# Attention: the order of VectorE's work within a group of heads, and who copies the transposed outputs

## The chip, the cores and the metric

One core of a Trainium2 chip runs the whole kernel. The metric is the device time of one execution in microseconds (us); the time of a kernel is the median of its runs. Engines are called as in the profile: PE (TensorE), its weight loads (PEld), DVE (VectorE), ACT (ScalarE), POOL (GpSimd), SP (SyncE, which only issues DMAs here).

## The reference

Two layers, each attention-like and then feed-forward, on 16 sequences of 256 tokens of width 128, with residual additions. The change touches the first part alone, causal attention with 16 heads of width 8:

```python
q = jnp.einsum('bthc,oc->btho', xh, Wq) * scale
k = jnp.einsum('bthc,oc->btho', xh, Wk) * scale
v = jnp.einsum('bthc,oc->btho', xh, Wv)
scores = jnp.einsum('bihc,bjhc->bhij', q, k)
scores = jnp.where(j > i, -jnp.inf, scores)
attn = jax.nn.softmax(scores, axis=-1)
y = jnp.einsum('bhij,bjhc->bihc', attn, v).reshape(b, t, d)
return y @ Wu.T + bu
```

The other three parts (a mixture of experts, a delta-rule attention, a feed-forward layer with quantized weights and inputs) follow in order and are as they were.

## The kernel before

The program runs in stages: a layer norm, attention, and then the three other parts. In the attention stage each engine has its own list of instructions, written out by hand, and works through it strictly in order; semaphores join the lists. All loops are unrolled: 16 sequences `b`, in each four groups `g` of four heads, so 64 groups `n = 4b + g`. Heads of a group are handled as two pairs, (0, 1) and (2, 3), each head with a PSUM bank of its own (2 to 5).

For one group the work goes through the engines like this.

- TensorE projects queries and keys (`project_qk`, L476) into bank 1, one sequence ahead. ScalarE takes a signed copy (`split`, L664 and L665), and VectorE adds the other part (`join`, L758 and L760), which gives `qs` and `ks`. The bank is free for the next projection when the join is done (`qk_ready`).
- TensorE computes scores of a group (L487) two groups ahead of their use, to find each row's maximum. VectorE reduces them, head by head (`maxima`, L766), combines two halves (`tops`, L773), GpSimd lays the maxima out as columns (L717 to L721), TensorE transposes these (`turn_max`, L508), and VectorE puts them into the queries (`with_max`, L778).
- TensorE then computes the transposed scores with the maximum already subtracted (L498, L501), ScalarE exponentiates (`exponents`, L671), GpSimd zeroes the future (L729), TensorE multiplies with the values (`outputs`, L521 and L525), and ScalarE stores the sums (`store_outputs`, L678).

A group has two bursts on TensorE (`burst`, s = 0 and s = 1). The first computes the transposed scores of pair (2, 3) of the group and the scores of pair (0, 1) two groups ahead; the second has the pairs the other way round. Each begins with masks (L481) into the banks that the exponentials have left, and waits for the maxima of the banks that it overwrites (`max_done`); the first also waits for `with_max` of its group. Between the two stand the outputs of the group before and `turn_max`. After the second stand `project_qk` of the next sequence, which waits for the join of the same phase (`qk_ready`, n + 4), in group 0 `project_v` (L463) and in group 2 `turn_v` (L469), both of which wait for `with_max` (`qm_ready`, n + 2), and then a piece of the end of the sequence before: in groups 0 and 1 the transposes of its outputs (L535), in group 2 of its divided outputs (`turn_y`, L541), in group 3 the product with Wu (`unify`, L549).

VectorE has the matching pieces, called the tail here: in group 0 the residual addition and its statistics for the sequence two before (`add`, L797 and L127), in groups 1 and 2 the division by the softmax sum (`divide`, L784 and L785), in group 3 the copy of the transposed outputs to SBUF (`store_y`, L791). The first sequence has no tail, the second no addition. In the last one nothing is projected and only group 0 has a join.

VectorE's list for a group was: tops, join, maxima of pair (0, 1), with_max, tail, maxima of pair (2, 3). ScalarE's: exponentials of pair (2, 3), in groups 0 and 2 `store_outputs`, exponentials of pair (0, 1), split, and in groups 0 and 2 a copy of v (L652, L657).

Of the kernel before, what the change touches and what calls it, by code (L numbers as in the profile page):

```python
# [12 lines left out]
ACT = mybir.ActivationFunctionType  # L13
# [3 lines left out]
B, T, D = 16, 256, 128  # L17
# [4 lines left out]
G = 4  # L22
# [77 lines left out]
def build(nc, t):  # L100
    ctx = ExitStack()
    with ctx:
# [4 lines left out]
        bank = [ctx.enter_context(nc.psum_tensor(f"bank{i}", [P, 512], F32)) for i in range(8)]  # L107
# [7 lines left out]
        def col(k):  # L115
            return const[:, C_COL + k:C_COL + k + 1]
# [178 lines left out]
        with s:  # L295
# [121 lines left out]
            ynT = sba("ynT", [P, T])  # L417
# [9 lines left out]
            A_BANK, U_BANK, Y_BANK = 2, 6, 7  # L427
# [14 lines left out]
            def b_after(b, first):  # L442

                return not isinstance(b, int) or b >= first

            with nc.Block() as block:
# [201 lines left out]
                @block.scalar  # L648
                def _(act):
                    def store_v(b):  # L650
                        act.wait_ge(v_full, b + 1)
                        act.activation(vT[:, :], bank[0][:, 0:T], ACT.Identity).then_inc(vt_ready, 1)  # L652

                    def store_va(b, par):
                        act.wait_ge(vt_full, b + 1)
                        after(act, p_used, (b - 1) * G)
                        act.activation(va[:, par, :, :, 0:DH],  # L657
                                       bank[0][:, 0:2 * D].rearrange("p (u h c) -> p u h c", u=2, h=H),
                                       ACT.Identity).then_inc(va_ready, 1)

                    def split(n, g):
                        act.wait_ge(qk_full, n + 1)
                        after(act, qk_ready, n - 1)
                        act.activation(tmp[:, g % 2, 0, :], bank[1][:, 0:T], ACT.Identity, scale=col(QSGN))  # L664
                        act.activation(tmp[:, g % 2, 1, :], bank[1][:, T:2 * T], ACT.Identity, bias=col(KBIAS),  # L665
                                       scale=col(KSGN)).then_inc(part, 1)

                    def exponents(n, g, pair):
                        for r in pair:
                            act.wait_ge(st_full, n * R + (TURN[r] + 1))  # L670
                            act.activation(prob[:, g % 2, r, :], bank[A_BANK + r][:, 0:3 * P],  # L671
                                           ACT.Exp).then_inc(p_ready, 1)

                    def store_outputs(b, half):
                        act.wait_ge(p_used, b * G + half * 2 + 2)
                        if half == 0:
                            after(act, ut_full, b * 2)
                        act.activation(usb[:, 2 * half:2 * half + 2, :].rearrange("p g t -> p (g t)"),  # L678
                                       bank[U_BANK][:, :], ACT.Identity).then_inc(u_ready, 1)

                    def phase(b, par, _=None):
                        first, final = known(b, 0), known(b, B - 1)
                        for g in range(G):
                            n = b * G + g
                            after(act, p_used, n - 1)
                            exponents(n, g, PAIRS[1])
                            if g == 0 and not first:
                                store_outputs(b - 1, 1)
                            elif g == 2:
                                store_outputs(b, 0)  # L690
                            exponents(n, g, PAIRS[0])
                            if not final:
                                split(n + 4, g)
                                if g == 0:
                                    store_v(b + 1)
                                elif g == 2:
                                    store_va(b + 1, 1 - par)

                    store_v(0)
                    split(0, 0)  # L700
                    split(1, 1)
                    store_va(0, 0)
                    split(2, 2)
                    split(3, 3)
                    sequences(act, phase)
                    store_outputs(B - 1, 1)

                @block.gpsimd
                def _(pool):
# [41 lines left out]
                def _(dve):  # L751
                    v = Tally(dve, chain)

                    def join(n, par, g):

                        dve.wait_ge(part, n + 1)
                        after(dve, st_full, (n - 7) * R)
                        dve.scalar_tensor_tensor(out=qs[:, par, g, :], in0=bank[1][:, 0:T], scalar=col(QKEEP),  # L758
                                                 in1=tmp[:, g % 2, 0, :].bitcast(F32), op0=ALU.mult, op1=ALU.add)
                        dve.scalar_tensor_tensor(out=ks[:, par, g, :], in0=bank[1][:, T:2 * T], scalar=col(KKEEP),  # L760
                                                 in1=tmp[:, g % 2, 1, :].bitcast(F32), op0=ALU.mult,
                                                 op1=ALU.add).then_inc(qk_ready, 1)

                    def maxima(n, g, r):
                        dve.wait_ge(s_full, n * R + r + 1)
                        dve.tensor_reduce(mx[:, :, g * R + r], bank[A_BANK + r][:, 0:3 * P].rearrange(  # L766
                            "p (k j) -> p k j", k=3), AX.X, ALU.max).then_inc(max_done, 1)
# [13 lines left out]
                    def divide(b, u):  # L781
                        dve.wait_ge(ut_full, b * 2 + u + 1)
                        ut = bank[Y_BANK][:, :].rearrange("p (h c) -> p h c", h=H)
                        v.step(dve.reciprocal(rden[:, u, :], ut[:, :, DH]))  # L784
                        dve.tensor_tensor(yn[:, u, :, :], ut[:, :, 0:DH],  # L785
                                          rden[:, u, :].unsqueeze(2).broadcast_to((P, H, DH)),
                                          ALU.mult).then_inc(yn_ready, 1)

                    def store_y(b):
                        dve.wait_ge(yt_full, b + 1)  # L790
                        dve.tensor_copy(ynT[:, :], bank[Y_BANK][:, 0:T]).then_inc(ynT_ready, 1)  # L791

                    def add(b):
                        dve.wait_ge(out_full, b + 1)
                        dve.wait_ge(biased, b + 1)
                        xt = x[:, bass.ts(b, 2), :]
                        dve.tensor_tensor(xt, bank[Y_BANK][:, 0:2 * D].rearrange("p (u d) -> p u d", u=2), xt,  # L797
                                          ALU.add).then_inc(x_done, 1)
                        dve.wait_ge(x_done, b + 2)
                        measure(dve, b * 2, 2)  # L800

                    def phase(b, par, loop=None):
                        first, final = known(b, 0), known(b, B - 1)
                        for g in range(G):
                            n = b * G + g
                            more = not (final and g == G - 1)
                            ahead = not (final and g >= 2)
                            if more:
                                tops(n + 1, (g + 1) % G)
                            if not final or g == 0:  # L810
                                join(n + 3, par if g == 0 else 1 - par, (g + 3) % G)
                            if ahead:
                                for r in PAIRS[0]:
                                    maxima(n + 2, (g + 2) % G, r)
                            if more:
                                with_max(n + 1, par if g < G - 1 else 1 - par, (g + 1) % G)
                            if g == 0:
                                if b_after(b, 2):
                                    add(b - 2)
                            elif not first:  # L820
                                if g < 3:
                                    divide(b - 1, g - 1)
                                else:
                                    store_y(b - 1)
                            if ahead:
                                for r in PAIRS[1]:
                                    maxima(n + 2, (g + 2) % G, r)
# [16 lines left out]
                    add(B - 2)  # L844
                    for u in range(2):
                        divide(B - 1, u)
                    store_y(B - 1)
                    add(B - 1)


# [1280 lines left out]
```

## Time and profile before

| | |
|---|---|
| median of 3 runs | 1296.11 us (1294.88 to 1298.85) |
| profiled execution | 1296.34 us, span 1294.6 us |
| attention stage | about 40 to 326 us of the span |
| busy over the span | PE 83%, PEld 63%, DVE 82%, ACT 63%, POOL 17% |

The page has the busy time of each engine, the span in 40 slices, and the costliest groups of instructions. The timeline lists one engine's instructions in order of start: start and duration in us, then engine, line, operation, what it writes and reads, how many consecutive ones are merged in the row (a duration is that of all of them), and in brackets the engine's idle time before it and what ended that. Consecutive instructions of VectorE and ScalarE overlap by up to 0.1 us. The start of a burst is read at its first weight load (PEld L498).

### The profile page before, as it was taken

The page shows a single profiled execution, that of the slowest core. Times are in us where ns is not written, and L with a number is a line of the kernel's source. Part 1 is how long each engine was busy: PE and PEld are TensorE (multiplying, and loading weights), DVE is VectorE, ACT ScalarE, POOL GpSimd, SP SyncE. Part 2 cuts the span into 40 slices and gives each one's busy share as a digit, 9 for nine tenths or more (in the row PEclk, how much of TensorE's full clock was granted, in tenths as well). Part 3 has the DMA queues.
Part 4 walks back from the last instruction along what each step waited for, and adds up shares of the span by engine and source line. Part 5 has one row for each costly group of instructions (what it writes and reads, how often), then busy time and mean ns, then how long its engine had stood idle before and what let it go on. Part 6 is the DMA issues. An engine that isn't in the chain of part 4 may idle for free. (4 is left out here: it accounts for less than half of the span.)

```text
span 1294.6 us, 20094 instructions
## 1 busy us (share of the span) xinstructions
PE 1078.5 (83%) x6555; PEld 817.0 (63%) x6555; DVE 1066.5 (82%) x3020; ACT 811.3 (63%) x1525; POOL 224.5 (17%) x549
## 2 busy tenths in 40 slices
PE   2688888887787899999999978969888888457785
PEld 2355555554765677888888854448777777444565
DVE  6589999997476589788777774969999999969996
ACT  3466677765487788999999976745444444226341
POOL 1266666654022000000000000000000000002330
PEclk9999999999589899999999988979999999878897
DMA  3241111100000123111121100000000000000000
GB/s 114 65 166 43 50 50 51 51 26 1 1 1 1 35 84 92 48 49 49 45 64 49 49 9 1 1 1 1 1 1 1 1 1 1 1 18 1 17 23 27
DMA packets 36056, 41.69 MB, mean 32 GB/s; under 512 B 3008, under 2 KB 25264, under 8 KB 35952
## 3 DMA queue, kind: packets, MB, share of 16 engines
q1 hardware_dynamic: 35952, 40.41, 10.2%
q8 instruction: 53, 0.87, 0.3%
q14 instruction: 51, 0.42, 0.1%
HBM read 33.40 MB, written 7.00 MB: 31 GB/s over the span
## 5 line engine op out<-in xcount | busy, mean ns | idle before, releaser
L1207 DVE TENSOR_TENSOR ffn_hl<-ffn_hid,ffn_hh 128x512 fp32r<-128x512 f32 x256 | 173.3, 689 | 85.2 <-ACT ffn_hh L1148 83.1
L1140 ACT ACTIVATE ffn_hid<-bank,ffn_b1T 128x512 f32<-128x512 f32 x256 | 176.1, 688 | 33.6 <-PE bank L1046 26.6
L1730 ACT ACTIVATE delta_kwq<-bank 128x512 f32<-128x512 f32 x192 | 107.1, 604 | 121.1 <-DVE delta_corr L1760 82.1
L2039 POOL TENSOR_TENSOR fp_hid<-fp_silu,fp_up 128x352 f32<-128x352 f32 x32 | 34.4, 1093 | 810.1 <-ACT fp_up L1968 758.0
L1148 ACT ACTIVATE ffn_hh<-ffn_hid 128x512 fp32r<-128x512 f32 x256 | 161.9, 632 | 8.2
L671 ACT ACTIVATE att_prob<-bank 128x384 f32<-128x384 f32 x256 | 111.7, 488 | 82.0 <-PE bank L501 81.9
L766 DVE TENSOR_REDUCE att_mx<-bank 128x3 f32<-128x384 f32 x256 | 129.6, 549 | 5.1 <-PE bank L487 4.3
L1677 PE MATMUL bank<-delta_kq,delta_sel 128*128 128x256 f32 x512 | 116.2, 381 | 0.0
L729 POOL TENSOR_SCALAR_AFFINE_SELECT att_prob<-att_prob 128x256 f32<-128x256 f32 x256 | 100.2, 408 | 89.5 <-ACT att_prob L671 89.5
L1044 PE MATMUL bank<-ffn_xh,ffn_w1h 128*128 128x512 f32 x256 | 106.8, 417 | 0.0
L1677 PEld LDWEIGHTS bank<-delta_kq,delta_sel 128*128 128x128 f32 x512 | 96.2, 190 | 12.5
L1062 PE MATMUL bank<-ffn_hh,ffn_w2h 128*128 128x512 f32 x256 | 101.1, 395 | 2.4 <-DVE ffnw_w1n L1241 2.0
L1045 PE MATMUL bank<-ffn_xh,ffn_w1l 128*128 128x512 f32 x256 | 102.8, 402 | 0.0
L1046 PE MATMUL bank<-ffn_xl,ffn_w1h 128*128 128x512 f32 x256 | 102.2, 399 | 0.0
L1063 PE MATMUL bank<-ffn_hh,ffn_w2l 128*128 128x512 f32 x256 | 101.7, 397 | 0.0
L1064 PE MATMUL bank<-ffn_hl,ffn_w2h 128*128 128x512 f32 x256 | 101.6, 397 | 0.0
L1687 PE MATMUL bank<-delta_mkq,const 128*128 128x256 f32 x256 | 64.5, 409 | 37.6 <-DVE delta_corr L1760 37.6
L1786 DVE TENSOR_TENSOR delta_mkq<-delta_state,delta_kwq 128x512 f32<-128x512 f32 x128 | 82.3, 684 | 9.5 <-ACT delta_kwq L1730 9.5
L1687 PEld LDWEIGHTS bank<-delta_mkq,const 128*128 128x128 f32 x256 | 51.0, 204 | 50.6 <-DVE delta_corr L1760 43.3
L498 PE MATMUL bank<-att_qm,att_ks 26*128 26x256 f32 x256 | 50.1, 374 | 32.7 <-DVE att_mx L766 22.1
L1677 PE MATMUL bank<-delta_wu,delta_sel 128*128 128x256 f32 x256 | 59.8, 388 | 8.8 <-PEq L1455 8.8
L498 PEld LDWEIGHTS bank<-att_qm,att_ks 26*128 26x128 f32 x256 | 27.6, 185 | 60.7 <-DVE att_mx L766 37.5
(242 smaller groups left out, 2468.2 us busy)
## 6 DMA issues: line engine op xcount, KB each, us to landing
ffnw_w1n<-gates SPq DMA_DIRECT2D x64, 256.0 KB, 3.1
att_stack<-att_halves SPq DMA_DIRECT2D x64, 128.0 KB, 2.7
att_halves<-att_xs SPq DMA_DIRECT2D x16, 256.0 KB, 2.2
x<-in_L_attn_x SPq DMA_DIRECT2D x4, 512.0 KB, 6.2
ffnw_w2n<-in_L_ffn_w SPq DMA_DIRECT2D x1, 2048.0 KB
out_x<-x SPq DMA_DIRECT2D x8, 256.0 KB, 2.2
fp4w<-ffnw_w2n SPq DMA_DIRECT2D x1, 560.0 KB, 3.1
const<-in_const SPq DMA_DIRECT2D x1, 400.0 KB
```

The source lines that it names most:

```text
L671: act.activation(prob[:, g % 2, r, :], bank[A_BANK + r][:, 0:3 * P], ACT.Exp).then_inc(p_ready, 1)
L766: dve.tensor_reduce(mx[:, :, g * R + r], bank[A_BANK + r][:, 0:3 * P].rearrange("p (k j) -> p k j", k=3), AX.X, ALU.max).then_inc(max_done, 1)
L1044: pe.matmul(out, w1h[:, n, :], xhs, start=True, stop=False)
L1045: pe.matmul(out, w1l[:, n, :], xhs, start=False, stop=False)
L1046: pe.matmul(out, w1h[:, n, :], xls, start=False, stop=True).then_inc(h_full, 1)
L1063: pe.matmul(out, w2l[:, n, :], hh[:, n % 4, :], start=False, stop=False)
L1140: act.activation(hid[:, n % 4, :], bank[n % 4][:, :], ACT.Gelu_apprx_tanh, bias=b1T[:, n:n + 1]).then_inc(hid_ready, 1)
L1148: act.activation(hh[:, n % 4, :], hid[:, n % 4, :], ACT.Identity).then_inc(hh_ready, 1)
L1207: dve.tensor_tensor(hl[:, n % 4, :], hid[:, n % 4, :], hh[:, n % 4, :].bitcast(F32), ALU.subtract).then_inc(hl_ready, 1)
L1677: last = pe.matmul(bank[RING[m % EARLY]][:, j * NBT:(j + 1) * NBT], sel[:, 2 * (m % 4) + j, :], rows, start=True, stop=True)
L1687: pe.matmul(bank[4][:, 0:NBT], ident, rows[:, e], start=(e == 0), stop=False, skip_group_check=True)
L1730: act.activation(to[:, e:e + 2], bank[RING[m % EARLY]][:, :].rearrange("p (e m b) -> p e m b", e=2, b=B), ACT.Identity).then_inc(spread_in, 1)
```

## The change

On VectorE the tail moves up behind the tops, the first pair's maxima come next, and the join follows them: tops, tail, maxima of pair (0, 1), join, with_max, maxima of pair (2, 3). The copy of group 3 is no longer VectorE's: ScalarE does it (`store_y`), in group 3 between its two pairs of exponentials, and once more at the end of the stage.

```diff
@@ ScalarE
+                    def store_y(b):
+                        act.wait_ge(yt_full, b + 1)
+                        act.activation(ynT[:, :], bank[Y_BANK][:, 0:T], ACT.Identity).then_inc(ynT_ready, 1)
...
                             elif g == 2:
                                 store_outputs(b, 0)
+                            elif g == 3 and not first:
+                                store_y(b - 1)
                             exponents(n, g, PAIRS[0])
...
                     store_outputs(B - 1, 1)
+                    store_y(B - 1)
@@ VectorE
-                    def store_y(b):
-                        dve.wait_ge(yt_full, b + 1)
-                        dve.tensor_copy(ynT[:, :], bank[Y_BANK][:, 0:T]).then_inc(ynT_ready, 1)
...
                             if more:
                                 tops(n + 1, (g + 1) % G)
-                            if not final or g == 0:
-                                join(n + 3, par if g == 0 else 1 - par, (g + 3) % G)
+                            if g == 0:
+                                if b_after(b, 2):
+                                    add(b - 2)
+                            elif not first and g < 3:
+                                divide(b - 1, g - 1)
                             if ahead:
                                 for r in PAIRS[0]:
                                     maxima(n + 2, (g + 2) % G, r)
+                            if not final or g == 0:
+                                join(n + 3, par if g == 0 else 1 - par, (g + 3) % G)
                             if more:
                                 with_max(n + 1, par if g < G - 1 else 1 - par, (g + 1) % G)
-                            if g == 0:
-                                if b_after(b, 2):
-                                    add(b - 2)
-                            elif not first:
-                                if g < 3:
-                                    divide(b - 1, g - 1)
-                                else:
-                                    store_y(b - 1)
                             if ahead:
                                 for r in PAIRS[1]:
                                     maxima(n + 2, (g + 2) % G, r)
...
                     for u in range(2):
                         divide(B - 1, u)
-                    store_y(B - 1)
                     add(B - 1)
```

## Rows read from the trace of the kernel before

**Rows 1.** Stretch 220 to 300: busy us of PE, PEld, DVE, ACT, POOL; PEclk.

```profile
220.00:300.00 80.00, 70.08 (x853) 44.54 (x851) 72.99 (x193) 56.59 (x136) 47.96 (x145) 1.00 0.10 32
```

**Rows 2.** Who waited for whom, 100 to 300 us; total us, times, longest.

```profile
PEld bank L498 <- DVE att_mx L766: 29.9, 48, 0.7
```

**Rows 3.** Timeline of VectorE, group 0; start, duration, line, operation, count, idle before.

```profile
220.82 0.23 DVE L773 TENSOR_TENSOR att_mx<-att_mx 128x4 f32<-128x4 f32 x1
221.42 0.48 DVE L758 SCALAR_TENSOR_TENSOR att_qs<-bank,const,att_tmp 128x256 fp32r<-128x256 f32 x1 [0.37 <-ACT att_tmp L665]
...
222.22 1.01 DVE L766 TENSOR_REDUCE att_mx<-bank 128x3 f32<-128x384 f32 x2
223.15 0.41 DVE L778 TENSOR_TENSOR att_qm<-bank,att_qs 128x256 fp32r<-128x256 f32 x1
223.48 0.41 DVE L797 TENSOR_TENSOR x<-bank,x 128x256 f32<-128x256 f32 x1
...
224.33 1.01 DVE L766 TENSOR_REDUCE att_mx<-bank 128x3 f32<-128x384 f32 x2
```

**Rows 4.** Timeline of VectorE: end of group 3, then the tail of group 1.

```profile
219.29 0.41 DVE L791 COPY att_ynT<-bank 128x256 f32<-128x256 f32 x1
219.77 1.02 DVE L766 TENSOR_REDUCE att_mx<-bank 128x3 f32<-128x384 f32 x2
...
227.66 0.25 DVE L784 RECIPROCAL att_rden<-bank 128x16 f32<-128x16 f32 x1
...
228.15 1.01 DVE L766 TENSOR_REDUCE att_mx<-bank 128x3 f32<-128x384 f32 x2
```

**Rows 5.** Timeline of TensorE's weight loads over one sequence of four groups.

```profile
221.02 0.21 PEld L498 LDWEIGHTS bank<-att_qm,att_ks 26*128 26x128 f32 x2 [0.30 <-issue]
...
223.35 0.21 PEld L498 LDWEIGHTS bank<-att_qm,att_ks 26*128 26x128 f32 x2 [0.71 <-DVE att_mx L766]
...
224.04 0.31 PEld L463 LDWEIGHTS bank<-xnT,att_wv 128*128 128x128 f32 x2
...
225.56 0.21 PEld L498 LDWEIGHTS bank<-att_qm,att_ks 26*128 26x128 f32 x2 [0.43 <-issue]
...
228.00 0.30 PEld L476 LDWEIGHTS bank<-att_stack,att_wqk 128*128 128x128 f32 x2
...
229.39 0.21 PEld L498 LDWEIGHTS bank<-att_qm,att_ks 26*128 26x128 f32 x2 [0.31 <-issue]
...
232.43 0.24 PEld L469 LDWEIGHTS bank<-const,att_vT 128*128 128x128 f32 x2
...
233.57 0.21 PEld L498 LDWEIGHTS bank<-att_qm,att_ks 26*128 26x128 f32 x2 [0.31 <-issue]
...
237.75 0.21 PEld L498 LDWEIGHTS bank<-att_qm,att_ks 26*128 26x128 f32 x2 [0.30 <-issue]
```

**Rows 6.** Timeline of the last sequence's group 1, which has no join.

```profile
309.20 0.21 PEld L498 LDWEIGHTS bank<-att_qm,att_ks 26*128 26x128 f32 x2 [0.66 <-issue]
...
309.81 1.02 DVE L766 TENSOR_REDUCE att_mx<-bank 128x3 f32<-128x384 f32 x2 [0.63 <-PE bank L487]
...
311.02 0.18 PEld L498 LDWEIGHTS bank<-att_qm,att_ks 26*128 26x128 f32 x2 [0.21 <-DVE att_mx L766]
```

**Rows 7.** Timeline of VectorE, then TensorE, where a projection waited for a join.

```profile
42.30 0.47 DVE L760 SCALAR_TENSOR_TENSOR att_ks<-bank,const,att_tmp 128x256 fp32r<-128x256 f32 x1
...
42.83 0.80 PE L476 MATMUL bank<-att_stack,att_wqk 128*128 128x256 f32 x2 [1.93 <-DVE att_ks L760]
```

**Rows 8.** ScalarE: a 128x256 copy in the groups by line, exponentials in the timeline.

```profile
L657 ACT ACTIVATE att_va<-bank 128x256 f32<-128x256 f32 x16 | 6.4, 402 | 1.3 <-PE bank L469 1.3
...
219.70 0.87 ACT L671 ACTIVATE att_prob<-bank 128x384 f32<-128x384 f32 x2 [1.40 <-PE bank L501]
```

**Rows 9.** Timeline of TensorE's weight loads in sequence 0: bursts of groups 2, 3.

```profile
61.09 0.21 PEld L498 LDWEIGHTS bank<-att_qm,att_ks 26*128 26x128 f32 x2 [0.30 <-issue]
...
65.27 0.21 PEld L498 LDWEIGHTS bank<-att_qm,att_ks 26*128 26x128 f32 x2 [0.30 <-issue]
```

## The prediction, made before the result was known

> **What bounds the kernel now.** I read the page first: TensorE (83%) and VectorE (82%) are both busy, so neither share alone names the limit. The table by stretches then isolates the attention stage: from 220 to 300 us VectorE is busy 72.99 of 80 us, TensorE 70.08, ScalarE 56.59, GpSimd 47.96, and TensorE's granted clock is 1.00 [rows 1], so nothing of the clock has to be explained there. The list of waits says where TensorE stands: 29.9 us in 200 before L498, the first weight load of a burst of scores, until VectorE's maxima (L766) are done, never over 0.7 at once [rows 2].
>
> The timelines of one sequence show the pattern, which repeats every 16.73 us (first burst of group 0 at 221.02, of the next sequence's at 237.75). Its groups take 4.54 (to 225.56), 3.83 (to 229.39), and 8.36 for groups 2 and 3 together, 4.18 each [rows 5]. In group 0 VectorE ends the tops at 221.05, is idle 0.37 until ScalarE has the split that the join needs, joins until 222.22, and only then takes the first two maxima; TensorE's second burst has by then idled 0.71 and starts at 223.35 [rows 3, 5]. So the join, which nobody needs soon, stands ahead of the maxima, which TensorE waits for. Groups 2 and 3 have the same wait. In group 1 VectorE has no idle time.
>
> **The change, by a new schedule of one group.** All times count from the first burst's weight load. Terms: an operation's distance to the next one's start, since they overlap a little.
>
> - First maxima: they can start 0.61 after that load; the last sequence's group 1 has no join, and there VectorE waited for TensorE's scores and began at 309.81, the burst being at 309.20 [rows 6]. Before, they began 1.20 after it in group 0 (222.22 against 221.02) [rows 3, 5].
> - Join: the maxima occupy 0.93 (222.22 to 223.15), so it starts at 1.54; its two instructions occupy 0.80 (221.42 to 222.22). The running maximum is subtracted (L778) at 2.34, and after another 0.33 (223.15 to 223.48) the second maxima start at 2.67 [rows 3]. They last 1.01, to 3.68.
> - Next group's first burst: 0.22 after their end (225.34 to 225.56) [rows 3, 5]. The group's length: 3.90.
>
> The tail. Groups 1 and 2 divide: 0.49 (227.66 to 228.15) [rows 4]. The tops end 0.03 after the first burst's load (221.05 against 221.02) [rows 3, 5], so the divide is over at 0.52, inside the 0.61 in which VectorE would wait for scores anyway: cost nothing. If that cover went, each would add up to 0.49. Group 3 has no tail on VectorE. Group 0's add with its statistics occupies 0.85 (223.48 to 224.33) [rows 3], which ends at 0.88 and pushes the maxima by 0.27: VectorE's chain there gives 4.17.
>
> The tops stay first, so GpSimd's columns and their transposes come as before, and no DMA is moved. The copy (L791) leaves VectorE: 0.41, sixteen times. In the old group 3 it ended at 219.70, and the maxima behind it started only 0.07 later, at 219.77 [rows 4], so they waited for scores there, not for the copy: I give its removal nothing of its own. ScalarE does it in about 0.40 (its copy of the same size takes 402 ns) between its two pairs of exponentials of group 3, where it now idles 1.40 [rows 8]: nothing. If it came late it would hold the second pair, and from there TensorE's masks. At the very end of the stage copy replaces copy, 0.41 by 0.40.
>
> The Trainium skill (Perfetto Trace Analysis, Optimizing Scalar/DVE Operations) says that where VectorE is saturated, work that ScalarE can also do may be worth moving there. VectorE is at 91% here [rows 1]; by the rule the sixteen copies give back 6.6 us on top, by the row they give nothing. I follow the row, since what ends the wait there is TensorE.
>
> **What is late next.** The join now ends late, and TensorE waits for it before the next sequence's projection (L476), then in groups 0 and 2 for L778 before projecting or transposing v. Behind these, in order on TensorE, stand the transposes or products of the tail, two masks and the next first burst. How fast TensorE goes on after such a wait the steady rows do not show; bounds are 0.06 (the join's end at 42.77, the projection at 42.83) [rows 7] and 0.30, the longest idle "issue" before a first burst [rows 5]; the row of 42.83 is the same wait, so I take 0.06 and call it L.
>
> - Groups 1 and 3: the join ends at 2.42 (0.08 into the next operation). From projection to next first burst took 1.39 (228.00 to 229.39) [rows 5]: 2.42 + 0.06 + 1.39 = 3.87, just under VectorE's 3.90.
> - Group 2: L778 ends at 2.75; from the transposes of v to the burst took 1.14 (232.43 to 233.57) [rows 5]: 2.75 + 0.06 + 1.14 = 3.95. That 1.14 held a wait for exponentials, which come earlier now, so it is an upper bound; I keep 3.90, and 3.95 for the range.
> - Group 0: L778 ends at 3.02 (0.27 later); from the projection of v to the burst took 1.52 (224.04 to 225.56) [rows 5]: 3.02 + 0.06 + 1.52 = 4.60. This is over VectorE's 4.17: TensorE binds, and group 0 gains nothing (4.54 before).
>
> The exponentials bind nowhere: without VectorE's join TensorE went from first to second burst in 1.82 (309.20 to 311.02) [rows 6], so scores of the second burst are there at 1.82 + 0.61 = 2.43, before VectorE's 2.67.
>
> Sum of a sequence: 4.60 + 3 × 3.90 = 16.30 against 16.73, 0.43 less; 13 sequences (2 to 14) run this way: 5.6 us. Sequence 0 has no tail and gains in groups 2 and 3, 4.18 now (61.09 to 65.27) [rows 9], 0.28 each; sequence 1 likewise; the last one has no projection, so its group 0 falls to 4.17: 0.37. Together 1.5. The sum is 7.1. Later stages only shift. The profiled execution took 1296.34 us (span 1294.6 and 1.7 around it), 0.23 above the median of 1296.11: 1289.2 on its scale, 1289.0 as a median.
>
> **Rivals.**
>
> More is gained: TensorE's rest of group 0 shortens too (its 1.52 held part of a VectorE wait), and VectorE's 4.17 binds there: 15.87 a sequence, 0.86 less, 13 × 0.86 + 1.5 = 12.7, so 1283.4. For it speaks the idle 0.43 "issue" before 225.56 [rows 5]; against it that weight loads and transposes run back to back in that stretch. If the sixteen copies' 0.41 came back in full beside the forecast, 6.6 us more, it would be 1282.4; the 0.07 of [rows 4] speaks against it, and it has 0.02, counted here. This is what the Trainium skill's rule on the copy, above, would give.
>
> No change: TensorE goes on late after its new waits. With L open the groups are 4.54 + L, 3.81 + L, 3.89 + L, 3.81 + L, together 16.05 + 4L once L passes 0.09; at L = 0.17 that is 16.73, the old length, and the 1.5 of the ends are left: 1294.6. For it: L = 0.22 is what a first burst needs after the second maxima (225.34 to 225.56) [rows 3, 5]; against it: row 42.83. The Trainium skill (Perfetto Trace Analysis, Identifying Dependency Chains) says that an instruction with several waits may have separate waiting instructions put ahead of it. The projection of group 0 has two waits, the burst four: by that rule L would lie between 0.06 and 0.22.
>
> Slower: the same waits, each at L = 0.30: 17.25 a sequence, 0.52 more, 13 × 0.52 − 1 = 5.8, so 1301.9. It is over 0.3% from about L = 0.27 (17.13: 13 × 0.40 − 1 = 4.2). For it speaks only the 0.30 of "issue" [rows 5], which lies behind a mask and four waits; a second way to the same place is a copy on ScalarE that waits for its transposes, but these stand ahead of group 3's first burst in TensorE's order.
>
> **How the numbers follow.** The forecast has 0.62, more gain 0.14 (the copy's 0.02 in it), no change 0.17, slower 0.07. What can be told from no change here is about 0.3%, 3.9 us: faster is below 1292.2. The forecast's own range (group 2 at 3.95, group 0 between 4.45 and 4.65) is 1287.0 to 1290.3, all of it faster; part of the no-change case is too. Faster 0.75, within 0.3% 0.17, slower 0.08. The range reaches down to 1284.0, just short of the first rival's end, and up to 1294.5, where the sequences keep their old length; the slower case and the largest gains are left out.
>
> **What would show it.** In the changed profile: groups 1, 2 and 3 at 3.90 and group 0 near 4.60; the first maxima 0.61 after a first burst (0.88 in group 0); VectorE's wait for ScalarE's split (L758) gone; a new wait on TensorE, the projections for the join and for L778; second bursts near 1.8 after the first; ScalarE's copy hidden in group 3. The forecast is wrong if TensorE's wait behind the join is much over 0.1, if the divides push the maxima past 0.61, or if group 0 falls to 4.2.

## The result, and the profile after

The changed kernel takes 1278.59 us (median of 4 runs, 1276.87 to 1285.85), the kernel before beside it 1295.49 us (4 runs, 1290.72 to 1298.85). The ratio is 0.9896, 95% interval 0.9862 to 0.9929: 13.5 us less, between 9 and 18. The forecast was 7.1 us less, 1289.0 us, with a range of 1284.0 to 1294.5: the sign is right, the gain about twice as large, and the time lies under the range.

The profiled run took 1276.87 us (span 1275.2). TensorE is busy 84% of the span and VectorE 83%, where it was 83% and 82%: the shares hardly tell of the change. The stretch of 80 us that answers to [rows 1] does (the same columns):

```profile
205.00:285.00 80.00, 72.31 (x898) 46.16 (x894) 73.69 (x197) 60.51 (x146) 49.84 (x151) 1.00 0.12 38
```

898 matmuls instead of 853 and 146 instructions of ScalarE instead of 136 fit into it; the granted clock is 1.00 in both. VectorE is at 92%, where it was at 91%, though it has fewer instructions to a group.

The list of waits, 100 to 290 us, against [rows 2]:

```profile
PEld bank L498 <- issue: 21.3, 47, 0.7
PEld bank L476 <- DVE att_ks L767: 17.2, 48, 0.4
...
PEld bank L498 <- DVE att_mx L773: 10.2, 48, 0.3
...
DVE att_mx L773 <- PE bank L487: 7.8, 13, 0.7
```

TensorE's wait for the maxima (L773 now, L766 before) fell from 29.9 us to 10.2. New is the projection's wait for the join (L767), 0.36 each time, and the idle "issue" time before L498 rose from 15.9 to 21.3 us. So a good part of the wait on the weight loads has moved and not gone; the gain shows in the matmuls, which are busy 72.31 of 80 us instead of 70.08. VectorE waits for scores in one group of four.

The timeline of TensorE's weight loads over one sequence, against [rows 5]; groups start at 210.76, 214.97, 218.87 and 222.76, the next sequence at 226.66:

```profile
210.76 0.21 PEld L498 LDWEIGHTS bank<-att_qm,att_ks 26*128 26x128 f32 x2 [0.52 <-issue]
...
212.63 0.21 PEld L498 LDWEIGHTS bank<-att_qm,att_ks 26*128 26x128 f32 x2 [0.26 <-DVE att_mx L773]
...
213.35 0.30 PEld L476 LDWEIGHTS bank<-att_stack,att_wqk 128*128 128x128 f32 x2 [0.39 <-DVE att_ks L767]
...
213.69 0.30 PEld L463 LDWEIGHTS bank<-xnT,att_wv 128*128 128x128 f32 x2
...
214.97 0.18 PEld L498 LDWEIGHTS bank<-att_qm,att_ks 26*128 26x128 f32 x2 [0.21 <-issue]
...
218.87 0.21 PEld L498 LDWEIGHTS bank<-att_qm,att_ks 26*128 26x128 f32 x2 [0.55 <-issue]
...
222.76 0.21 PEld L498 LDWEIGHTS bank<-att_qm,att_ks 26*128 26x128 f32 x2 [0.50 <-issue]
...
226.66 0.21 PEld L498 LDWEIGHTS bank<-att_qm,att_ks 26*128 26x128 f32 x2 [0.53 <-issue]
```

The groups take 4.21, 3.90, 3.89 and 3.90, together 15.90 against 16.73. The second burst follows the first after 1.87 in group 0 and 1.79 to 1.82 in the others, where it took 2.33 in groups 0, 2 and 3.

VectorE's timeline of group 0 beside it, and the first maxima of group 3, against [rows 3, 4]:

```profile
210.57 0.17 DVE L780 TENSOR_TENSOR att_mx<-att_mx 128x4 f32<-128x4 f32 x1
210.65 0.42 DVE L800 TENSOR_TENSOR x<-bank,x 128x256 f32<-128x256 f32 x1
...
211.51 1.01 DVE L773 TENSOR_REDUCE att_mx<-bank 128x3 f32<-128x384 f32 x2
212.43 0.47 DVE L765 SCALAR_TENSOR_TENSOR att_qs<-bank,const,att_tmp 128x256 fp32r<-128x256 f32 x1
212.83 0.47 DVE L767 SCALAR_TENSOR_TENSOR att_ks<-bank,const,att_tmp 128x256 fp32r<-128x256 f32 x1
213.22 0.41 DVE L785 TENSOR_TENSOR att_qm<-bank,att_qs 128x256 fp32r<-128x256 f32 x1
213.55 1.01 DVE L773 TENSOR_REDUCE att_mx<-bank 128x3 f32<-128x384 f32 x2
...
223.37 1.02 DVE L773 TENSOR_REDUCE att_mx<-bank 128x3 f32<-128x384 f32 x2 [0.63 <-PE bank L487]
```

The join runs straight behind the maxima, with no wait for ScalarE's split. In group 3 the maxima start 0.61 after the burst at 222.76. ScalarE's copy, in its timeline, and what follows it:

```profile
224.11 0.39 ACT L683 ACTIVATE att_ynT<-bank 128x256 f32<-128x256 f32 x1
225.11 0.87 ACT L671 ACTIVATE att_prob<-bank 128x384 f32<-128x384 f32 x2 [0.61 <-PE bank L501]
```

ScalarE still waits 0.61 for TensorE after the copy: it is hidden.

### The profile page after: what moved, and what is told of

It is laid out like the page before. It is cut to its first block and busy times, and to the rows that moved or that the text cites. A ratio compares the mean times of both kernels' runs of the same rounds, so it can differ in the third digit from the quotient of the medians.

```text
span 1275.2 us, 20094 instructions
## 1 busy us (share of the span) xinstructions
PE 1065.0 (84%) x6555; PEld 809.0 (63%) x6555; DVE 1056.7 (83%) x3004; ACT 816.1 (64%) x1541; POOL 224.6 (18%) x549
## 5 line engine op out<-in xcount | busy, mean ns | idle before, releaser
L773 DVE TENSOR_REDUCE att_mx<-bank 128x3 f32<-128x384 f32 x256 | 130.0, 551 | 17.2 <-PE bank L487 13.4
L487 PE MATMUL bank<-att_ks,att_qs 24*128 24x256 f32 x512 | 64.3, 335 | 0.0
L498 PE MATMUL bank<-att_qm,att_ks 26*128 26x256 f32 x256 | 49.8, 378 | 15.5 <-DVE att_mx L773 14.3
```

## The experiments

Lengths are from first burst to first burst, medians over sequences 3 to 12, the numbers in microseconds; "sequence" is their sum. Groups 1 to 3 came as forecast, so the question was why group 0 took 4.21 instead of 4.60. Theory A: TensorE binds there, as forecast, behind the projection of v (L463), but its own work from there to the next burst is about 1.28, not 1.52. Theory B: VectorE's chain of tops, addition, statistics, maxima and join binds there.

| kernel | groups 0 to 3 | sequence | ratio to before, 95% interval |
|---|---|---|---|
| before | 4.54 3.83 4.18 4.18 | 16.73 | |
| after | 4.21 3.90 3.90 3.90 | 15.90 | 0.9896 (0.9862 to 0.9929) |
| e1_again | 4.21 3.90 3.90 3.90 | 15.90 | 0.9918 (0.9891 to 0.9944) |
| e2_maxima_first | 4.74 4.39 4.39 4.23 | 17.75 | 1.0130 (1.0097 to 1.0164) |
| e3_tail_first | 4.71 4.16 4.21 4.18 | 17.26 | 1.0044 (1.0027 to 1.0060) |
| e4_copy_alone | 4.54 3.83 4.18 4.18 | 16.72 | 1.0030 (1.0015 to 1.0045) |
| e5_copy_back | 4.21 3.90 3.90 3.90 | 15.91 | 0.9905 (0.9879 to 0.9931) |
| e6_statistics | 4.08 3.90 3.90 3.90 | 15.77 | 0.9904 (0.9876 to 0.9932) |
| e7_v_last | 4.11 3.90 3.90 3.90 | 15.80 | 0.9890 (0.9855 to 0.9925) |
| e8_both | 3.99 3.90 3.90 3.90 | 15.68 | 0.9872 (0.9837 to 0.9908) |
| e9_old_statistics | 4.32 4.05 4.18 4.18 | 16.73 | 1.0017 (0.9997 to 1.0036) |
| e10_before_again | 4.54 3.83 4.18 4.17 | 16.72 | 0.9992 (0.9981 to 1.0004) |

### The two kernels again: e1_again, e10_before_again

No edit: e1_again is the changed kernel, e10_before_again the kernel before, each timed once more against the kernel before.

> The changed kernel unchanged, timed again. In its first profile a sequence takes 15.90 us (16.73 before) and the attention stage ends 14.5 us earlier, but the whole span is 19.4 us shorter. Theory: the change is worth 13 sequences of 0.83 (10.8 us) and 1.5 to 3.7 us at the stage's ends, 12.3 to 14.5 us in all; the rest of the 19.4 lies in the stages behind, where the stretches of low granted clock fell otherwise. Then sequences take 15.90 again, and the median of the pairs is 12 to 15 us below before (ratio 0.989 to 0.991), while the time behind the attention stage differs between two profiles of this same kernel by a few us. Rival: the stages behind gain too, and the ratio is near 0.985 (19 us).

> The kernel before, unchanged, as if it were a variant. It asks what a difference between two medians, and between the stretches behind the attention stage of two profiles, is worth. Theory: the ratio is 1.000 within 0.002, a sequence takes 16.73, and the time behind the attention stage lies within 5 us of the 968.7 of the first profile, with other stretches of low granted clock. Rival: that time is the same to within 1 us, and the 4.9 us less of the changed kernel's first profile were its own.

e1_again: median 1281.79 us (six runs, 1276.96 to 1286.46) against 1292.78, 10.6 us less, where 12 to 15 was expected. The lengths of the groups repeat to 0.01. So the two measurements give gains of 0.8% and 1.0%, with intervals that reach from 0.6% to 1.4%, and single runs of the changed kernel differ by up to 9.5 us. e10_before_again has 0.9992, no difference.

### One half of the new order: e2_maxima_first

From the kernel before; the tail stays behind L778, and so ahead of the second maxima.

```diff
-    if not final or g == 0:
-        join(n + 3, par if g == 0 else 1 - par, (g + 3) % G)
     if ahead:
         for r in PAIRS[0]:
             maxima(n + 2, (g + 2) % G, r)
+    if not final or g == 0:
+        join(n + 3, par if g == 0 else 1 - par, (g + 3) % G)
```

> Old order with one edit: the first pair's maxima ahead of the join; tail and copy stay behind L778 on VectorE. Theory (VectorE's chain, counted from a first burst): maxima 0.61, join 1.55, L778 2.33, tail 2.66, then the second maxima only behind the tail: group 0 4.74, groups 1 and 2 4.38, group 3 4.28, a sequence 17.78, so slower than before by some 13 x 1.05 = 14 us (1310). Rival: the maxima's place is what gave the gain, and alone it gives most of the 0.83 a sequence (about 16.0 to 16.3, 1285 to 1291).

The sequence takes 17.75, and the kernel is 1.3% slower than before. VectorE's timeline of a group with a divide:

```profile
224.18 1.02 DVE L766 TENSOR_REDUCE att_mx<-bank 128x3 f32<-128x384 f32 x2 [0.72 <-PE bank L487]
...
226.24 0.25 DVE L784 RECIPROCAL att_rden<-bank 128x16 f32<-128x16 f32 x1
...
226.72 1.01 DVE L766 TENSOR_REDUCE att_mx<-bank 128x3 f32<-128x384 f32 x2
...
228.57 1.02 DVE L766 TENSOR_REDUCE att_mx<-bank 128x3 f32<-128x384 f32 x2 [0.64 <-PE bank L487]
```

VectorE stands idle 0.72 before the first maxima, which is the place for the tail, and the divide's 0.48 (226.24 to 226.72) delays the second maxima, and with them the next first burst. The group is 4.39 long (224.18 to 228.57), 0.49 more than 3.90: the price which the prediction put on a divide that loses its cover.

### The other half: e3_tail_first

From the kernel before; the tail goes ahead of the join, the first maxima stay behind it.

```diff
     if more:
         tops(n + 1, (g + 1) % G)
+    (the tail: add, divide or store_y)
     if not final or g == 0:
         join(n + 3, par if g == 0 else 1 - par, (g + 3) % G)
     if ahead:
         for r in PAIRS[0]:
             maxima(n + 2, (g + 2) % G, r)
     if more:
         with_max(n + 1, par if g < G - 1 else 1 - par, (g + 1) % G)
-    (the tail)
```

> Old order with the other edit: the tail (with the copy, still on VectorE) moves up behind the tops, ahead of the join; the first maxima stay behind the join. Theory: the tail fills the time in which the join waited for ScalarE, but the first maxima come at 1.20 to 1.54 after the first burst, so the second burst comes at 2.34 to 2.68, and the next group follows 1.86 behind that: groups 4.52, 4.18, 4.18, 4.18, a sequence 17.06, slower than before by 13 x 0.33 = 4.3 us (about 1300). Rival: taking the idle time out of VectorE is what gave the gain; then a sequence is near VectorE's own work, 15.6 to 16.0 (1281 to 1287).

0.4% slower than before. The sequence takes 17.26 where 17.06 was expected; the difference is in group 0, 4.71. TensorE's weight loads there:

```profile
226.82 0.21 PEld L498 LDWEIGHTS bank<-att_qm,att_ks 26*128 26x128 f32 x2 [0.30 <-issue]
...
229.54 0.21 PEld L498 LDWEIGHTS bank<-att_qm,att_ks 26*128 26x128 f32 x2 [1.10 <-DVE att_mx L766]
...
230.00 0.30 PEld L476 LDWEIGHTS bank<-att_stack,att_wqk 128*128 128x128 f32 x2
230.23 0.31 PEld L463 LDWEIGHTS bank<-xnT,att_wv 128*128 128x128 f32 x2
...
231.52 0.18 PEld L498 LDWEIGHTS bank<-att_qm,att_ks 26*128 26x128 f32 x2 [0.21 <-issue]
```

and VectorE's second maxima there:

```profile
230.15 1.02 DVE L766 TENSOR_REDUCE att_mx<-bank 128x3 f32<-128x384 f32 x2 [0.39 <-PE bank L487]
```

The second burst now waits 1.10 for maxima that stand behind addition and join. Then TensorE goes through without a wait on VectorE: 2.72 + 0.46 + 0.23 + 1.29 = 4.70, the last term from L463 (230.23) to the next burst (231.52). This is the first direct sight of theory A's 1.28, in an order that VectorE does not bind at that place: the second maxima end at 231.17, 0.35 before the burst, and 0.22 would have been enough.

So each half alone costs time and both together save it. The gain of the change is no sum over its parts.

### The copy: e4_copy_alone, e5_copy_back

e4 is the kernel before with the copy on ScalarE and nothing else:

```diff
+    (ScalarE, g == 3, between the exponentials)  store_y(b - 1)
-    (VectorE, tail of g == 3)                    store_y(b - 1)
```

e5 is the changed kernel with the copy back on VectorE, as group 3's tail behind the tops:

```diff
     elif not first and g < 3:
         divide(b - 1, g - 1)
+    elif not first:
+        store_y(b - 1)
```

> Old order, only the copy of the transposed outputs goes to ScalarE. Theory of the prediction: worth nothing, since the second maxima of group 3 wait for scores there and not for the copy: group 3 stays at 4.18, a sequence at 16.73, the time within 0.2% of before. Rival (the Trainium skill's rule, Perfetto Trace Analysis, Optimizing Scalar/DVE Operations, taken in full): 16 x 0.41 = 6.6 us less, group 3 at 3.77, ratio 0.995.

> The changed order, but the copy of the transposed outputs stays on VectorE, as group 3's tail ahead of the maxima. Theory: it fits into the 0.63 in which VectorE waits for scores there, so group 3 stays at 3.90 and a sequence at 15.90, and the ratio to before is that of the changed kernel (0.990 to 0.992). Rival: on a VectorE that is the bound of three groups the copy's 0.41 counts: group 3 at 4.31, a sequence 16.31, 5 us more than the changed kernel (ratio 0.995).

No group changes in either. VectorE's timelines of group 3, first e4's:

```profile
234.39 0.41 DVE L785 TENSOR_TENSOR att_qm<-bank,att_qs 128x256 fp32r<-128x256 f32 x1
235.20 1.02 DVE L773 TENSOR_REDUCE att_mx<-bank 128x3 f32<-128x384 f32 x2 [0.39 <-PE bank L487]
```

then e5's:

```profile
223.84 0.42 DVE L791 COPY att_ynT<-bank 128x256 f32<-128x256 f32 x1
224.64 1.02 DVE L766 TENSOR_REDUCE att_mx<-bank 128x3 f32<-128x384 f32 x2 [0.38 <-PE bank L487]
```

In the old order VectorE waits 0.39 for scores where the copy stood; in the new order the copy fits into the wait, of which 0.38 is left. The copy is worth nothing in either place: the saved time is all the order's. The Trainium skill (Perfetto Trace Analysis, Optimizing Scalar/DVE Operations) says that moving work to ScalarE may make sense where VectorE is saturated. Taken in full, that was 6.6 us for the sixteen copies; the two runs show none of it, with VectorE busy 89% (e4) and 94% (e5) of 80 us of the stage.

e4's ratio, 0.3% slower (3.9 us, between 2 and 6), misses the 0.2% that was expected. It has no place in the groups, and in e4's profile the time behind the attention stage is as before (968.8 us, against 968.7). Where it arises stays open.

### Group 0: e6_statistics, e7_v_last, e8_both

e6 takes time from VectorE's chain alone: the two statistics instructions of the addition move to group 3, three groups later, into a place where VectorE waits.

```diff
     if g == 0:
         if b_after(b, 2):
-            add(b - 2)
+            add(b - 2, False)            # addition without statistics
     elif not first and g < 3:
         divide(b - 1, g - 1)
+    elif g == 3 and b_after(b, 2):
+        statistics(b - 2)
```

e7 takes work from behind TensorE's wait alone: the transposes of the tail go ahead of the projection of v, which waits for L778. e8 has both edits.

```diff
     project_qk(b + 1, g)
-    (g == 0: project_v, g == 2: turn_v, each behind its wait for qm_ready)
     if not first:
         (turn_outputs, turn_y or unify)
+    (g == 0: project_v, g == 2: turn_v, each behind its wait for qm_ready)
```

> The changed kernel with the two statistics (L127) of group 0's tail moved to group 3, where VectorE has no tail and is idle 0.63 ahead of the maxima. In the changed kernel group 0 takes 4.21 and the others 3.90. Theory A: TensorE binds group 0: the projection of v follows the end of L778 by 0.06, and from it to the next first burst it is 1.28. Without the statistics the first maxima start at 0.61 and not 0.75, all is 0.14 earlier, and group 0 takes 4.07; a sequence 15.76, 1.8 us less in all. Theory B: VectorE binds group 0 (its chain was predicted at 4.17), and without the statistics it falls to the 3.90 of the others, a sequence to 15.59, 4 us less.

> The changed kernel; on TensorE, behind the second burst's projection, the piece of the sequence before goes ahead of the projection (group 0) or transposes (group 2) of v, so that these wait for L778 under other work. Theory A (TensorE binds group 0): the 0.11 by which L463 came later than right behind the projection goes, group 0 falls from 4.21 to 4.10, a sequence to 15.79, 1.4 us less. Theory B (VectorE binds it): nothing changes, 4.21 and 15.90.

> The changed kernel with both edits, the statistics in group 3 and v last on TensorE. Theory A: from the projection to the next first burst without a wait 1.51, the projection at 2.45: group 0 takes 3.96, a sequence 15.66, 3.1 us less than the changed kernel. Theory B: 3.90 for group 0 and 15.60.

Group 0 takes 4.08, 4.11 and 3.99: each time what A expected (4.07, 4.10, 3.96), and not B's (3.90, 4.21, 3.90). e6, weight loads of TensorE in group 0, and between them VectorE's first maxima:

```profile
210.37 0.21 PEld L498 LDWEIGHTS bank<-att_qm,att_ks 26*128 26x128 f32 x2 [0.52 <-issue]
...
210.98 1.02 DVE L773 TENSOR_REDUCE att_mx<-bank 128x3 f32<-128x384 f32 x2 [0.29 <-PE bank L487]
...
213.17 0.30 PEld L463 LDWEIGHTS bank<-xnT,att_wv 128*128 128x128 f32 x2
...
214.45 0.18 PEld L498 LDWEIGHTS bank<-att_qm,att_ks 26*128 26x128 f32 x2 [0.21 <-issue]
```

and e7:

```profile
211.37 0.21 PEld L498 LDWEIGHTS bank<-att_qm,att_ks 26*128 26x128 f32 x2 [0.53 <-issue]
...
213.96 0.30 PEld L476 LDWEIGHTS bank<-att_stack,att_wqk 128*128 128x128 f32 x2 [0.39 <-DVE att_ks L768]
214.21 0.47 PEld L535 LDWEIGHTS bank<-const,att_usb 128*128 128x128 f32 x4
214.64 0.30 PEld L463 LDWEIGHTS bank<-xnT,att_wv 128*128 128x128 f32 x2
...
215.49 0.18 PEld L498 LDWEIGHTS bank<-att_qm,att_ks 26*128 26x128 f32 x2 [0.21 <-issue]
```

In e6 the first maxima start 0.14 earlier, at 0.61 again (210.98 against 210.37), and the piece behind the projection of v moves up with them, 1.28 long as in the changed kernel (213.17 to 214.45). In e7 VectorE's list is untouched, so under B nothing could move; but the four transposes (L535) now run while TensorE would wait for L778, and only 0.85 is left behind L463.

e8 is the shortest, 15.68 a sequence, 13 × 0.22 = 2.9 us under the changed kernel. Its median is 1278.20 us, its ratio 0.9872; the intervals overlap with the changed kernel's, so that it is faster is shown by the groups, and not by the times. The same holds for e6 and e7.

### The same tail in the old order: e9_old_statistics

From the kernel before, with the statistics moved to group 3 ahead of the join.

```diff
+    if g == 3 and b_after(b, 2):
+        statistics(b - 2)
     if not final or g == 0:
         join(n + 3, par if g == 0 else 1 - par, (g + 3) % G)
...
-            add(b - 2)
+            add(b - 2, False)
```

> The kernel before, old order, only the statistics of group 0's tail moved to group 3, ahead of its join, where VectorE was idle 0.37. This asks what the 1.52 from the projection of v to the next first burst was, the term of the prediction for group 0. Theory A: 0.24 of it was a wait for VectorE's second maxima; with these 0.40 earlier TensorE's own 1.28 is left, and group 0 falls from 4.54 to 4.30; group 3 grows by 0.05 at most: a sequence 16.54. Theory B: the 1.52 was TensorE's own work, group 0 stays at 4.54, a sequence at 16.73 to 16.78.

VectorE's second maxima and TensorE's weight loads in group 0, against the 1.52 of [rows 5]:

```profile
222.87 1.02 DVE L766 TENSOR_REDUCE att_mx<-bank 128x3 f32<-128x384 f32 x2
...
222.95 0.31 PEld L463 LDWEIGHTS bank<-xnT,att_wv 128*128 128x128 f32 x2
...
224.25 0.18 PEld L498 LDWEIGHTS bank<-att_qm,att_ks 26*128 26x128 f32 x2 [0.21 <-issue]
```

With VectorE's second maxima early enough (they end at 223.89, 0.36 before the burst), L463 to the next burst takes 1.30 in the old order too, and group 0 falls to 4.32 (4.30 expected). The sequence stays at 16.73, where 16.54 was expected. VectorE's timeline shows what I missed, the joins of groups 1 and 2:

```profile
224.52 0.48 DVE L758 SCALAR_TENSOR_TENSOR att_qs<-bank,const,att_tmp 128x256 fp32r<-128x256 f32 x1 [0.37 <-ACT att_tmp L665]
...
228.70 0.48 DVE L758 SCALAR_TENSOR_TENSOR att_qs<-bank,const,att_tmp 128x256 fp32r<-128x256 f32 x1 [0.27 <-ACT att_tmp L665]
```

In the kernel before group 1's join never waited, since group 0's lateness had given ScalarE time for its split. Now it waits 0.37 (the first row; group 2's waits 0.27, and waited 0.40 before), and group 1 takes 4.05 instead of 3.83: what group 0 gained is given back. So in the old order a shorter group 0 only uncovers the join's wait for the split; the new order fills that time with the first maxima.

## Why the prediction was wrong

**What held.** The schedule of groups 1 to 3: 3.90 forecast, 3.90 measured, with each of its terms in place: first maxima 0.61 after the burst, second bursts near 1.8, the split's wait gone, the divides at no cost, the copy hidden and worth nothing. L, the time that TensorE needs after the join, was taken as 0.06; the join ends at 213.30 and L476 is loaded at 213.35, 0.05. The projection of v follows the end of L778 (L785 in the changed kernel, 213.63) after 0.06. The two rivals with a large L have therefore no ground. The Trainium skill (Perfetto Trace Analysis, Identifying Dependency Chains) says that separate waiting instructions may stand ahead of one that waits for several engines. These two waits are for VectorE alone, and a price of up to 0.22, as the prediction read that page, does not show at them.

**The step that failed: group 0, 4.60 forecast, 4.21 measured.** The mechanism was right: TensorE binds there, behind L778 and the projection of v. Two sizes in it were wrong, together 0.39.

- The 1.52 from the projection of v to the next burst was read as TensorE's work. It held a wait. In [rows 3] the second maxima end at 225.34 and the burst follows 0.22 later, at 225.56 [rows 5]: this is the same 0.22 that the forecast used for VectorE's chain, so the burst there was VectorE's to release, and the row's "0.43 issue" hid the wait. The prediction also called 0.30 the longest idle "issue" before a first burst, though this 0.43 stands in the same rows: the odd row was the sign of the wait. TensorE's own piece is 1.28 (213.69 to 214.97), 1.29 in e3 and 1.30 in e9: 0.24 too much. The first rival, with a chance of 0.14, named just this. That its 15.87 a sequence comes near the measured 15.90 is luck: it let VectorE's chain bind at 4.17, where TensorE binds at 4.21 and VectorE's chain would give 4.02 (below).
- The first maxima of group 0 were put at 0.88 after the burst and start at 0.75 (211.51 against 210.76). The forecast let the addition begin at the end of tops; it begins 0.08 after their start (210.65 against 210.57), while their row shows 0.17. The Trainium skill (Perfetto Trace Analysis, Optimizing Scalar/DVE Operations) says that a VectorE instruction's access overhead appears about doubled in its profiled time, since the write-acknowledgement half overlaps with the next instruction; the 0.09 of overlap here (0.17 less 0.08) fits that. L778 thus ended at 2.87 instead of 3.02, and 2.87 + 0.06 + 1.28 = 4.21.

VectorE's chain would give group 0 in 4.02: the second maxima end at 214.56, and 0.22 later is 214.78, under TensorE's 214.97. So both bounds were lower than forecast, TensorE's by 0.39 and VectorE's by 0.15, and TensorE's stayed the later one.

**What the sum became.** From the first burst of sequence 2 to that of sequence 15 the profile of before has 217.52 us (87.15 to 304.67), that of after 206.88 (83.53 to 290.41): 10.6 less, where 13 × 0.43 = 5.6 was forecast; 13 × 0.39 = 5.1 is the difference. The other sequences: the second fell from 16.73 (as e10_before_again has it; the first profile of before had a stretch of low granted clock there) to 15.78, 0.95 and not 0.56; the last, up to the end of the last statistics (L127), from 21.26 to 20.96, 0.30 and not 0.37. That these two are close is luck: the last sequence's group 3 starts 9.95 after its first burst instead of 11.20, and most of this 1.25 is lost again before the stage ends. Together 11.9 us, between the 10.6 and the 13.5 of the two measurements.

**What the change has no part in.** The two single profiles differ by 19.4 us of span, more than this sum. The rest lies outside the sequences compared here. From the end of the attention stage to the end of the span the profile of before has 968.7 us, that of after 963.8, but e1_again, the same kernel, has 968.7 too, and all profiles here lie between 963.7 and 969.0. Sequence 0 took 16.81 in the profile of after, 18.49 in that of before, 20.61 in e1_again and 17.46 in e10_before_again. Of these, the profiles of after and e10_before_again have a slow pace of TensorE up to the same time, about 57.0 us (see the last section), and can be compared: 0.65 less, where 0.56 was forecast. So of the distance between 1289.0 and 1278.59 about 5 us is the failed step and 0.4 the second sequence; the rest, some 5 us, is no more than such differences between runs of one kernel. The last section shows what goes with them. By e1_again's ratio the time on the first scale would be 1285.5 us (0.9918 × 1296.11), inside the range; the cause is the same.

## What to carry to other kernels

An interval read between two instructions of one engine is its work only if nothing else released the second one: set the end of each operation that the second waits for beside it, and where the usual wake-up distance (here 0.22) fits, take the wait out before the interval goes into a new schedule. Where two engines bind by turns, test both parts of an edit alone before crediting either: here each half of the new order was slower and the whole 1% faster. And a high busy share did not tell what an operation was worth (the copy, on a VectorE busy 91%, was worth nothing); the idle time in front of the one behind it did.

## What the hardware showed that I had not expected

Two profiles of the same kernel ran sequence 0 at two paces, and the clock in the views did not tell. The groups by line of TensorE, 60 to 68 us (count, then busy us and mean ns), first the profile of after:

```profile
L487 PE MATMUL bank<-att_ks,att_qs 24*128 24x256 f32 x18 | 2.4, 334 | 0.0
```

then e1_again:

```profile
L487 PE MATMUL bank<-att_ks,att_qs 24*128 24x256 f32 x12 | 2.4, 494 | 0.0
```

The same matmul takes half as long again, as do the other lines of that window (L521 613 ns for 381, L508 448 for 300), until about 69.5 us; sequence 0 is 3.8 us longer for it (20.61 against 16.81). The views give a granted clock of 1.00 (2.4 GHz) for this stretch of both profiles. But the clock records of e1_again begin only at 69.5 us, just where the slow pace ends, so its 1.00 before that is no measurement. The records of e4_copy_alone reach back to 30.9 us. From 50 to 58 us its groups by line have for L487:

```profile
L487 PE MATMUL bank<-att_ks,att_qs 24*128 24x256 f32 x12 | 2.4, 494 | 0.0
```

and the same stretch for all matmuls (length, busy us and count, granted clock, DMA share, GB/s):

```profile
50.00:58.00 8.00, 7.04 (x46) 0.50 0.01 2
```

At this granted clock of 0.50 (1.2 GHz) L487 takes the same 494 ns as in e1_again, L521 the same 613 and L508 the same 448. So the slow pace of e1_again is, by these equal times, that of the lower clock, though its own clock is not recorded there. The clock rises at 57.0 us in the profile of after and at 58.2 in e4; in e1_again the pace rises at about 69.5. Why it rose later there is open.

This is 3.8 of the 9.1 us by which the two executions of one kernel differ (1276.87 and 1285.97); 4.9 lie behind attention. There, stretches at a granted clock of 0.5 sum to 134.7 us in the profile of after and to 156.7 us in e1_again's, 22 us more at the lower level. Over all twelve profiles the two with the least of it, that of after and e3_tail_first (134.7 and 134.6 us), have 963.8 and 963.7 us behind attention, the ten others (145 to 157 us) between 966.1 and 969.0. So the time behind attention goes with the clock there and not with the change: a single profile is no measure of a change of 1%.
